# Projection split without GpSimd, and projection pieces and attention iterations written out in a row

## The edit

In `project` the full float32 copy is gone: ScalarE casts the high part from PSUM, VectorE forms the rest straight from PSUM (product times scale, less the high part), ScalarE casts the middle part from the rest, VectorE forms the low part. GpSimd only sets the ones. The eight pieces are written out in a row. In `attend` the sixteen iterations are written out in a row on every engine.

```diff
@@ -278,7 +278,7 @@
     def wait_parts(self, eng):
 
         for stored in self.parts_out:
-            eng.wait_ge(stored, 16 + BATCH // 2 * self.OUTS)
+            eng.wait_ge(stored, BATCH // 2 * self.OUTS)
 
     @staticmethod
     def of(a, r0, r1):
@@ -329,32 +329,30 @@
         xt = [rows.spare(which, AHEAD - 1) for which in range(2)]
         wqkv = sb("wqkv", [P, 3, P], F32)
 
-        full, rest = ([rows.spare(c, u).rearrange("p (w n) -> p w n", w=2) for c in range(CHUNKS)] for u in (1, 2))
+        rest = [rows.spare(c, 1).rearrange("p (w n) -> p w n", w=2) for c in range(CHUNKS)]
         part = rows.part
         ps = ctx.enter_context(nc.psum_tensor("ps_qkv", [P, CHUNKS, 3, GROUP], F32))
         w_in, ones_set = sem("qkv_w_in"), sem("ones_set")
         x_in = [sem("x_in0"), sem("x_in1")]
-        projected, copied, rested, split = sem("projected"), sem("copied"), sem("rested"), sem("split")
+        projected, high_made, rested, mid_made = sem("projected"), sem("high_made"), sem("rested"), sem("mid_made")
+        values_made, split = sem("values_made"), sem("split")
         parts_out, OUTS = rows.parts_out, rows.OUTS
-
-        FREE = 2
+        SCALE = (float(HDIM) ** -0.5, 1.0)
+        PIECES = [(t, t // CHUNKS % 2, t % CHUNKS) for t in range(BATCH * CHUNKS)]
         block = ctx.enter_context(nc.Block())
 
-        def groups(eng, body):
-
-            with eng.Fori(0, BATCH // 2) as i:
-                for u in range(2):
-                    for c in range(CHUNKS):
-                        body(CHUNKS * (2 * i + u) + c, i, u, c)
+        def parts_of(u, c, which):
+            return [part[:, u, which, p, c * GROUP:(c + 1) * GROUP] for p in range(PARTS)]
 
         @block.sync
         def _(sp):
             def load(b):
-                sp.wait_ge(projected, 3 * CHUNKS * b + 3)
+                if b >= 2:
+                    sp.wait_ge(projected, 3 * CHUNKS * (b - 1))
                 sp.dma_start(xt[b % 2][:, :], n.ins["x_t"][:, b * SEQ:(b + 1) * SEQ]).then_inc(x_in[b % 2], 16)
 
             def store(b):
-                sp.wait_ge(split, 2 * (FREE + CHUNKS * b) + 2 * CHUNKS)
+                sp.wait_ge(split, 2 * CHUNKS * (b + 1))
                 for which in range(2):
                     sp.dma_start(n.parts[which, :, b, :, :].rearrange("s p t -> p s t"),
                                  part[:, b % 2, which, :, :]).then_inc(parts_out[b % 2], 16)
@@ -366,7 +364,7 @@
             for b in range(2):
                 load(b + 2)
                 store(b)
-            sp.wait_ge(parts_out[0], 16 + OUTS)
+            sp.wait_ge(parts_out[0], OUTS)
             rows.load(sp, 0, 0)
             for b in range(2, BATCH):
                 store(b)
@@ -375,24 +373,16 @@
         def _(pool):
             ones = n.values[:, :, :].rearrange("p t (h c) -> p t h c", h=HEADS)[:, :, :, HDIM:VCOLS]
             pool.memset(ones, 1.0).then_inc(ones_set, 1)
-            pool.sem_inc(split, 2 * FREE)
-
-            def body(t, i, u, c):
-                for which in range(2):
-                    _, mid, low = (part[:, u, which, p, c * GROUP:(c + 1) * GROUP] for p in range(PARTS))
-                    pool.wait_ge(rested, 4 * t + 2 * which + 2)
-                    pool.tensor_tensor(low, rest[c][:, which, :], mid, ALU.subtract).then_inc(split, 1)
-            groups(pool, body)
 
         @block.tensor
         def _(pe):
-            pe.sem_inc(projected, 3 * CHUNKS * FREE - 3 * CHUNKS + 3)
             pe.wait_ge(w_in, 16)
-
-            def body(t, i, u, c):
+            for t, u, c in PIECES:
                 if c == 0:
-                    pe.wait_ge(x_in[u], 16 * i + 16)
-                pe.wait_ge(copied, 3 * t + 3)
+                    pe.wait_ge(x_in[u], 16 * (t // (2 * CHUNKS)) + 16)
+                if t >= CHUNKS:
+                    pe.wait_ge(rested, 2 * (t - CHUNKS) + 2)
+                    pe.wait_ge(values_made, t - CHUNKS + 1)
                 for which in range(2):
                     pe.matmul(ps[:, c, which, :], wqkv[:, which, :], xt[u][:, c * GROUP:(c + 1) * GROUP],
                               start=True, stop=True).then_inc(projected, 1)
@@ -401,43 +391,50 @@
                     last = pe.matmul(ps[:, c, 2, k * P:(k + 1) * P], xt[u][:, at:at + P], wqkv[:, 2, :],
                                      start=True, stop=True)
                 last.then_inc(projected, 1)
-            groups(pe, body)
 
         @block.scalar
         def _(act):
-            act.sem_inc(copied, 3 * FREE)
-            for u in range(2):
-                act.sem_inc(parts_out[u], 16)
-            def body(t, i, u, c):
-                done = 3 * CHUNKS * (FREE - 1) + 3 + 3 * t
-                if c == 0:
-                    act.wait_ge(parts_out[u], 16 + OUTS * i)
-                for which in range(2):
-                    scale = float(HDIM) ** -0.5 if which == 0 else 1.0
-                    act.wait_ge(projected, done + which + 1)
-                    act.wait_ge(split, 2 * t + which + 1)
-                    act.activation(full[c][:, which, :], ps[:, c, which, :], ACT.Copy, scale=scale)
-                    act.activation(part[:, u, which, 0, c * GROUP:(c + 1) * GROUP], ps[:, c, which, :], ACT.Copy,
-                                   scale=scale).then_inc(copied, 1)
-                act.wait_ge(projected, done + 3)
+            def high(t, u, c, which):
+                act.wait_ge(projected, 3 * t + which + 1)
+                act.activation(parts_of(u, c, which)[0], ps[:, c, which, :], ACT.Copy, scale=SCALE[which]).then_inc(high_made, 1)
+
+            def mid(t, u, c, which):
+                act.wait_ge(rested, 2 * t + which + 1)
+                act.activation(parts_of(u, c, which)[1], rest[c][:, which, :], ACT.Copy).then_inc(mid_made, 1)
+
+            for t, u, c in PIECES:
+                if c == 0 and t >= 2 * CHUNKS:
+                    act.wait_ge(parts_out[u], OUTS)
+                high(t, u, c, 0)
+                high(t, u, c, 1)
+                mid(t, u, c, 0)
+                act.wait_ge(projected, 3 * t + 3)
                 act.activation(
-                    n.values[:, bass.ds(t * GROUP_TILES, GROUP_TILES), :]
+                    n.values[:, t * GROUP_TILES:(t + 1) * GROUP_TILES, :]
                     .rearrange("p t (h c) -> p t h c", h=HEADS)[:, :, :, 0:HDIM],
                     ps[:, c, 2, :].rearrange("p (t h c) -> p t h c", t=GROUP_TILES, h=HEADS),
-                    ACT.Copy).then_inc(copied, 1)
-            groups(act, body)
+                    ACT.Copy).then_inc(values_made, 1)
+                mid(t, u, c, 1)
 
         @block.vector
         def _(dve):
-            def body(t, i, u, c):
-                for which in range(2):
-                    high, mid, _ = (part[:, u, which, p, c * GROUP:(c + 1) * GROUP] for p in range(PARTS))
-                    left = rest[c][:, which, :]
-                    dve.wait_ge(copied, 3 * (FREE + t) + which + 1)
-                    dve.tensor_tensor(left, full[c][:, which, :], high, ALU.subtract).then_inc(rested, 1)
-                    dve.wait_ge(rested, 4 * t + 2 * which + 1)
-                    dve.tensor_copy(mid, left).then_inc(rested, 1)
-            groups(dve, body)
+            def left(t, u, c, which):
+                dve.wait_ge(high_made, 2 * t + which + 1)
+                dve.scalar_tensor_tensor(rest[c][:, which, :], ps[:, c, which, :], SCALE[which], parts_of(u, c, which)[0],
+                                         ALU.mult, ALU.subtract).then_inc(rested, 1)
+
+            def low(t, u, c, which):
+                dve.wait_ge(mid_made, 2 * t + which + 1)
+                dve.tensor_tensor(parts_of(u, c, which)[2], rest[c][:, which, :], parts_of(u, c, which)[1],
+                                  ALU.subtract).then_inc(split, 1)
+
+            for t, u, c in PIECES:
+                left(t, u, c, 0)
+                if t:
+                    low(*PIECES[t - 1], 1)
+                left(t, u, c, 1)
+                low(t, u, c, 0)
+            low(*PIECES[-1], 1)
 
 
 def attend(nc, n, rows):
@@ -474,10 +471,7 @@
         def iterations(eng, body):
 
             body(0, 0)
-            with eng.Fori(0, ITERS // AHEAD - 1) as k:
-                for u in range(AHEAD):
-                    body(AHEAD * k + 1 + u, (1 + u) % AHEAD)
-            for i in range(ITERS - AHEAD + 1, ITERS):
+            for i in range(1, ITERS):
                 body(i, i % AHEAD)
 
         def known(i, value):
```

## The program it belongs to

```python
# B=4, S=1024, DIM=128, HEADS=16, head width 8
qkv = x @ W_qkv.T
q, k, v = jnp.split(qkv, 3, axis=-1)            # each split into 16 heads
scores = einsum('bhqd,bhkd->bhqk', q, k) * 8 ** -0.5 - slopes * (pos_k - pos_q)
scores = jnp.where(pos_k > pos_q, finfo.min, scores)
out = einsum('bhqk,bhkd->bhqd', softmax(scores), v)
x = layernorm(x + out @ W_o.T)
x = layernorm(x + ternary_ffn(x))               # 128 -> 512 -> 512 -> 512 -> 128
x = layernorm(x + (x + gated_scan(x)))
x = layernorm(x + (shared_geglu(x) + geglu_of_expert[argmax(x @ Wg)](x)))
```

## Where the time went without the edit

| what | value |
|---|---|
| time, median of 3 runs | 1101.4 us (1098.07 to 1102.59) |
| the profiled execution, its own time | 1096.99 us |
| its span | 1095.2 us |
| TensorE busy | 930.1 us, 85% |
| VectorE busy | 828.2 us, 76% |
| ScalarE busy | 557.0 us, 51% |
| GpSimd busy | 315.3 us, 29% |
| first attention matmul starts | 45.76 us |
| first attention exponential starts | 83.56 us |
| last exponentials of the 12 score steps of iterations 0, 1, ..., 4 start | 109.64, 136.05, 162.42, 188.77, 215.13 us |
| idle of TensorE before score matmuls in 90 to 480 us that is put down to "issue" | 7.2 us in 2 stalls, the longest 3.7 us |

### Its profile

How to read it: one execution, slowest core, us unless ns; L and a number is a source line. 1 busy time by engine, 2 the same in 40 slices (tenths; PEclk the granted TensorE clock), 3 DMA queues, 4 the chain that set the end, 5 groups by cost and what they waited for, 6 DMA issues and landing times. The chain is left out here.

```text
span 1095.2 us, 23286 instructions
## 1 busy us (share of the span) xinstructions
PE 930.1 (85%) x6922; PEld 571.8 (52%) x6923; DVE 828.2 (76%) x2174; ACT 557.0 (51%) x861; POOL 315.3 (29%) x446
## 2 busy tenths in 40 slices
PE   6699999899998999986679998989988856589993
PEld 4333333334333333322457777777777645468882
DVE  5898999879997999968456788777787564267674
ACT  4306767667666767785443453534534411344441
POOL 5402222222222222242231324234232321232224
PEclk9658999989999999998798999999999986699997
DMA  4620111101110100034300000010000001312210
GB/s 161 222 78 15 32 32 33 35 30 32 32 33 32 32 32 32 2 117 159 109 1 10 24 7 31 1 29 29 1 21 1 20 20 49 135 43 66 62 44 29
DMA packets 30872, 51.20 MB, mean 47 GB/s; under 512 B 7576, under 2 KB 20376, under 8 KB 30384
## 3 DMA queue, kind: packets, MB, share of 16 engines
q1 hardware_dynamic: 27952, 43.04, 12.3%
q0 software_dynamic: 2816, 6.84, 1.7%
HBM read 34.36 MB, written 15.23 MB: 45 GB/s over the span
## 5 line engine op out<-in xcount | busy, mean ns | idle before, releaser
L713 ACT ACTIVATE probs<-ps_score 128x1024 f32<-128x1024 f32 (+3 forms) x384 | 290.6, 813 | 166.7 <-PE ps_score L630 165.4
L735 DVE TENSOR_REDUCE row_max<-ps_ring 128x1 f32<-128x512 f32 (+2 forms) x448 | 264.9, 644 | 33.5 <-PE ps_ring L609 22.2
L609 PE MATMUL ps_ring<-k_rows,q_rows 62*128 62x512 bf16 (+3 forms) x768 | 215.3, 353 | 21.6 <-DVE row_max L735 8.4
L588 POOL TENSOR_SCALAR_AFFINE_SELECT probs<-probs 128x256 f32<-128x256 f32 x256 | 106.2, 421 | 347.9 <-ACT probs L713 345.3
L647 PE MATMUL ps_out<-probs,v_quad 128*16 128x512 f32 (+3 forms) x1536 | 162.4, 495 | 1.2 <-ACT out_rows L702 0.7
L609 PEld LDWEIGHTS ps_ring<-k_rows,q_rows 62*128 62x128 bf16 x768 | 65.3, 95 | 186.3 <-DVE row_max L735 110.0
L630 PE MATMUL ps_score<-q_rows,k_rows 64*128 64x512 bf16 (+3 forms) x768 | 149.5, 335 | 15.3 <-issue 7.2
L735 DVE TENSOR_REDUCE row_max_late<-ps_ring 128x2 f32<-128x256 f32 (+2 forms) x192 | 103.6, 593 | 4.9 <-PE ps_ring L615 3.3
L1104 PE MATMUL ps_pair<-x_t,upper_parts 128*128 128x512 f32 x288 | 95.9, 423 | 11.0 <-DVE hid_b_whole L1324 6.9
L615 PE MATMUL ps_ring<-mask 64*128 64x64 bf16 x1024 | 97.7, 197 | 0.0
L615 PEld LDWEIGHTS ps_ring<-mask 64*128 64x128 bf16 x1024 | 83.9, 100 | 24.1 <-issue 6.9
(11 more groups left out here) (184 smaller groups left out, 1534.0 us busy)
## 6 DMA issues: line engine op xcount, KB each, us to landing
qk_parts<-probs SPq DMA_DIRECT2D x8, 768.0 KB, 5.7
expert_rows<-slots SPq DMA_DIRECT2D x40, 128.5 KB, 2.1
sb_e<-in_e SPq DMA_DIRECT2D x2, 2048.0 KB, 10.8
q_rows<-qk_parts SPq DMA_DIRECT2D x32, 96.0 KB
k_rows<-qk_parts SPq DMA_DIRECT2D x32, 96.0 KB
q_rows<-qk_parts SPq DMA_DIRECT2D x32, 64.0 KB
k_rows<-qk_parts SPq DMA_DIRECT2D x32, 64.0 KB
x_g<-in_x SPq DMA_DIRECT2D x8, 256.0 KB, 3.3
```

What stands on the lines that cost most here:

```text
L588: pool.affine_select(out=tile, in_=tile, compare_op=ALU.is_ge, fill=0.0, base=0, pattern=[[0, 2], [1, P]], channel_multiplier=-1).then_inc ...
L609: last = pe.matmul(out, q_rows[u][row(a, 0, MAX_ROWS), pair, qb * P:(qb + 1) * P], k_rows[u][row(a, 0, MAX_ROWS), pair, k0:k0 + nk], start ...
L713: act.activation(probs[:, s % (LAG + 1), 2 * pair:2 * pair + 2, span(s):GROUP], ps_score[:, 2 * pair:2 * pair + 2, span(s):GROUP], ACT.Exp ...
L735: dve.tensor_reduce(out, ps_ring[:, place[1], 0:len(heads) * nk].rearrange("p (m k) -> p m k", k=nk), axis=AX.X, op=ALU.max).then_inc(ring ...
```

## A guess before measuring

The prediction took projection (paced by VectorE and GpSimd) and attention (TensorE standing behind jumps back) to lie on the path that sets the end. 4 + 9.3 = 13.3 us off 1101.4 us gave 1088 us, range 1081 to 1094 us.

## On the chip

Run time went down by 0.64%.

The kernel takes 1090.04 us (median of 5 runs, 1089.93 to 1095.16) where the kernel before takes 1099.66 us (median of 5, 1098.07 to 1102.59). The ratio is 0.9936, with a 95% interval of 0.9914 to 0.9958: a gain of 0.4 to 0.9%, or 4.6 to 9.5 us. The medians lie 9.6 us apart, just above the upper end of that interval.

What follows compares the result with a forecast made beforehand.

Steps and rivals of the forecast that it cites:

- The jumps are worth 9.3 us: Attention: written in a row there is no jump back, so 5.2 and 3.9 us go, perhaps 0.4 us at the exit.
- the 0.4 us "perhaps" at the loop's exit: Attention: besides the two jumps back, leaving the loop might save another 0.4 us.
- The code in a row did not starve: Attention: no starving of the instruction stream expected, since the loop's first turn, straight code, ran at 26.4 us an iteration.
- TensorE stands at its own jump: Attention: behind each jump back TensorE stands with nothing to wait for; those iterations take 31.59 and 30.31 us, others 26.37.
- The projection is worth 4 us: Projection: the last piece ends near 39.5 us instead of 43.57 us, 4 us less.
- The pace of 3.1 us a piece: Projection: VectorE's four and ScalarE's five operations wait for each other in a ring, 3.1 us a piece, formerly 3.8.
- earlier end of the projection is earlier start of attention: Projection to attention: a later stage starts only when the one ahead is done, so the projection's 4 us count fully.
- The sum has no other term: Whole kernel: only projection and attention gains count, 4 + 9.3 = 13.3 us off 1101.4 us.
- The rival, 1105 us by instruction fetching: Attention: fetching three times the code costs 12 former loop iterations 1.4 us each, about 1105 us; no separate chance given.

## Looking back

### Why the prediction was right, and where it was not

The direction was right and the time within the range: 1088 us forecast, 1090.04 us measured. The gain was put too high, 13.3 us where the medians give 9.6 and the ratio 4.6 to 9.5 us. That the time came out within 2 us is in part luck: the forecast started from 1101.4 us, and the median of the kernel before turned out 1.7 us lower.

The main cause of the measured gain is that attention's hardware loop no longer jumps back. Of the four iterations in each turn, the one behind a jump took 31.59 us and 30.31 us where the others took 26.4; written in a row both take 26.45 us, 9.0 us less. With attention alone in a row the kernel took 1091.14 us beside 1098.95 us (ratio 0.9936), as much as the whole change (1090.04 us, ratio 0.9936) within the uncertainty; with the new projection alone it took 1095.64 us (ratio 0.9972).

*The jumps are worth 9.3 us.* Right in size for the two jumps, put at 5.2 and 3.9 us: 5.1 and 3.9 us went. (With the 0.4 us "perhaps" at the loop's exit the terms add up to 9.5 us; the forecast stays 1088 us.) The exit is not shown to be worth anything. The first iteration behind it went from 26.80 to 26.45 us, but with attention alone in a row it still took 26.73 us, and with attention's loop kept and the new projection 26.51 us. The code in a row did not starve: in iterations 1 to 14 no engine stands at its instruction stream for more than 0.9 us at a time, where it had been up to 4.0 us. The Trainium skill says in "Runtime: NRT & Kernel Launch", section Instruction fetch mechanics, that a taken branch to a target outside the fetched window makes the engine wait for the fetch, while straight code is prefetched; the traces agree, with stalls of 3.3 to 4.0 us on TensorE and 2.4 to 2.5 us on VectorE behind a jump and none above 0.9 us in the row.

*TensorE stands at its own jump.* True but incomplete, and a step that would have misled a smaller edit. With only TensorE's program in a row, VectorE's own stall of 2.4 and 2.5 us came to light and the two iterations behind the jumps still took 30.54 and 28.72 us. With everything but TensorE in a row they took 31.07 and 31.20 us. TensorE and VectorE each pay at their own jump, at about the same moment, and the shorter payment is hidden.

*The projection is worth 4 us.* Too high in the result, and wrong in two parts that nearly cancelled. The projection's last work (the last low part) was to end at 39.5 us and ended at 37.5 us (at 38.6 and 38.9 us in two other traces of the same projection). The pace of 3.1 us a piece was right (3.07 us), but ScalarE's first product was copied 1.9 us sooner. Of these, 1.3 us are its first table load, which had stood behind the wait for that product and now runs at 0.79 us, before any work; the rest is that TensorE started 0.5 us sooner, a start that varies by 0.3 us between traces of the same projection. Against that the step "earlier end of the projection is earlier start of attention" failed: of 6.0 us only 3.2 reached the first attention matmul. 1.1 us went to leaving the block, since the sync engine was still issuing stores (2.7 us for 1.6 us; with these stores taken out, 0.5 us), and 1.7 us to TensorE's wait for the row loads of iteration 0, which had been hidden while the projection was slower. With the stores of the last two sequences taken out of the projection that wait did not shrink but grew, from a start at 42.54 us to one at 47.56 us. That the stores hold up the rows was my explanation, and it fell. What makes the rows land so late stays open, since other loads ran beside them in that form.

*The sum has no other term.* Here some 2 us went astray. Iterations in a row take 26.45 us where those in the loop took 26.37, about 0.8 us over attention, and iteration 3 took 26.73 us (26.45 us with attention alone in a row). Iteration 15 took 23.05 us for 21.52 us, at a granted clock of 0.93 for 1.00. The runs don't tie that clock to the change: the kernel with only TensorE in a row and the changed kernel with its last stores moved had 21.52 and 21.53 us there, the kernel with attention alone in a row and the one with the projection alone 22.96 us. The 0.08 us of the plain iterations do not come from TensorE's row: with TensorE alone in a row they take 26.31 us, with all other engines in a row 26.44 us. Which of those engines it is stays open.

*The rival, 1105 us by instruction fetching.* It needed 1.4 us more for each former loop iteration; they took 0.08 us more.

### What to carry to other kernels

A hardware loop's jump back shows as one iteration in each turn that is longer than the rest, with "issue" before its first instruction. Compare the iteration behind the jump with its neighbours, and remove the jump on every engine that is busy there: here TensorE and VectorE each paid at their own, and taking it from the one that the profile named only uncovered the other. When a stage is made to end earlier, look up what the next stage waits for besides it: loads that had landed in time may set the new start.

### What the hardware showed unexpectedly

- A jump back over four iterations of attention cost TensorE a stall of 3.3 to 4.0 us (eight stalls in four traces) and VectorE, with TensorE's program in a row, one of 2.4 to 2.5 us.
- Such a stall costs more than its length when the granted clock falls behind it: behind VectorE stalls of 2.4 and 2.5 us, one iteration lost 4.2 us at a mean clock of 0.89 (0.50, which is 1.2 GHz, for some 6 us) and the other 2.4 us at 1.00 (2.4 GHz). With all but TensorE in a row a TensorE stall of 3.3 us at 0.89 cost 4.8 us, and one of 3.7 us at 0.95 cost 4.6 us.
- VectorE's cast to bfloat16 took 0.43 us with GpSimd idle (2 of 16 casts) and 1.26 us beside GpSimd's subtraction (the other 14) in the kernel before. The Trainium skill says in "SBUF — State Buffer", section Who interferes with whom, that a VectorE cast can take the port that it shares with GpSimd, and that one of the two then waits for the other; the two durations agree.
- The 14 row loads of iteration 0, issued within 9.3 us, kept the 16 DMA engines 19 to 23% busy where no store ran beside them (32 to 34 us). TensorE waited for them until 42.5 us with the stores behind them, and until 47.6 us with only the loads of constants behind them.
